# GNN kernel: the gathered rows P are added by VectorE to the scattered rows Q in PSUM, not by TensorE's identity product

## The chip, the cores and the metric

One core of a Trainium2 chip. The metric is the time of one execution on the device, in microseconds (us); the median of three runs of the kernel before is 915.01 us.

## What is computed

Four layers of a graph network over 3125 nodes of 128 features and 53125 edges, sorted by target, all in fp32. Before each layer stands a LayerNorm and a Relu, behind it a residual. The change lies in layer 0, whose messages are:

```python
msg_in = jnp.concatenate([x[src], x[dst], edge_attr], axis=-1)
msgs = jnp.maximum(msg_in @ mW1 + mb1, 0.0) @ mW2 + mb2
agg = jax.ops.segment_sum(msgs, dst, num_segments=num_nodes)
...
agg = agg / jnp.clip(cnt, 1.0)[:, None]
```

The other layers sum over edges without a product per edge, with weight 1, `edge_weight` or a degree factor; the kernel does them as dense products with count and weight matrices.

## The kernel before

`msg_in @ mW1 + mb1` is split by linearity: P = h W1a is computed per node and stored in DRAM (`p_rows`); the source's row of it is gathered per edge. Q = h W1b is computed for a window of 125 nodes, since edges are sorted by target, and is spread over the edges by a product with a matrix of window rows (`sT`), whose last three rows carry the two edge attributes and a one for the bias.

**The prologue** (0 to about 29 us). VectorE makes the LayerNorm's statistics in seven parts, GpSimd the normed rows (L801), TensorE transposes them and makes P, ScalarE evicts P (`read_P`), and SyncE stores each part. VectorE also turns the targets and sources into float (`dst_f`, `src_f`), TensorE transposes them (`edges`), VectorE makes from it the gather's indices (`idx`) and the targets by column (`dstT`). SyncE stores the window rows' source (`dst_row`), the attributes (`ea_rows`) and the edges in order (`edges_in_order`).

**The loop** has 104 turns, one for each quad q of 512 edges. All five engines go through it in an order that is written out by hand, each in its own stream, with semaphores:

- GpSimd (L812 to L825): four gathers of 128 rows for quad q, into one of six buffers `G` (GS = 6); for q of 6 and more it first waits until quad q - 6 was read.
- TensorE: `pre(q+1)` (L1792), for each of four columns an identity product that puts G into PSUM (L1796) and a product of `sT` and Q on top (L1797); `blocks` (L1827, L1829), which build count and weight matrices for the later layers out of bf16 one-hot operands, in two halves; `seg(q)` (L1810), the sum of the messages into a window; `q_window` (L1783); in three of seven turns from q = 27 a piece of layer 0's update (A, U or V).
- ScalarE: `relu(q+1)` (L961), which evicts the messages from PSUM to `R` (three buffers); `rows_off` and `window_rows` (L967, L974), which make `sT`; `read_blocks` (L986, L991), which evict the blocks; pieces of layer 0.
- VectorE, `turn_in_step`: `add` (L1299), the window's sum into ST; `mask_operand`, `weighed_operand`, `lo_operand` (L1322, L1331, L1335) for the blocks; `q_window` (L1306); `onehot` (L1312), four operations; and, in some turns, block degrees (L1381 to L1384, four times from q = 6 to 15) and the pieces of layer 0 (L1406 to L1442).
- SyncE: loads of `dst_row` and `ea_rows` for two quads at a time (`rows_of_two`), stores of the blocks.

**Behind the loop** (from about 603 us) stand the last piece of layer 0 and the dense layers (L1956, L1971).

`bank(0)` and `bank(1)` of PSUM hold the messages of even and odd quads. Names of tiles in the rows: `room` is a large buffer in SBUF that holds G, Qr, sT and the block operands; `g` is g3, which holds `R` and the one-hots; `ps` is PSUM.

Of the kernel before, what the change touches and what calls it, by code (L numbers as in the profile page):

```python
# [5 lines left out]
def gnn_kernel(nc, x_in, src_in, dst_in, ea_in, ew_in, mW1, mb1, mW2, mb2, uW1, ub1, uW2, ub2,  # L6
# [93 lines left out]
    with ctx:  # L100
# [264 lines left out]
        s_pre = sem("messages_in_psum")  # L365
        s_R = sem("messages_ready")
# [187 lines left out]
        def _(sp):  # L554
# [30 lines left out]
            for j in range(NC):  # L585
# [10 lines left out]
            for q0, q1 in ((0, QA), (QA, NQ)):  # L596
                sp.dma_start(win_tab[2 * q0:2 * q1, :].rearrange("(q j) c -> q (j c)", j=2), pw_i[q0:q1, 0:2 * QE])\
                    .then_inc(s_pst, 16)
            sp.dma_start(win_tab[2 * NQ:2 * NQ + 1, 0:2 * (HALO - QE)], pw_i[NQ - 1:NQ, 2 * QE:2 * HALO]).then_inc(s_pst, 16)
# [20 lines left out]
            for q in range(0, TS, 2):  # L620
                rows_of_two(q)

# [153 lines left out]
        def _(pool):  # L776
# [31 lines left out]
            for j in range(NC):  # L808
                normed_rows(j)
            pool.wait_ge(s_ea, 48)  # L810
# [33 lines left out]
            pool.wait_ge(s_pre, NQ)  # L844
# [50 lines left out]
        def _(act):  # L895
# [50 lines left out]
            for j in range(NC):  # L946
# [232 lines left out]
        def _(dve):  # L1179
# [48 lines left out]
            for j in range(NC):  # L1228
# [6 lines left out]
                if j == 3:  # L1235
                    dve.wait_ge(s_src, 48)
                    dve.tensor_copy(src_f, src_l).then_inc(s_srcf, 1)
                if j == 4:
                    dve.wait_ge(s_dst, 48)
                    link(dve.tensor_copy(dst_f, dst_l))  # L1240
# [221 lines left out]
            for n in range(LEAD):  # L1462
                q_window(n)
# [641 lines left out]
```

## Time and profile before

| | |
|---|---|
| median of 3 runs | 915.01 us (914.7 to 918.33) |
| the profiled execution | 917.49 us |
| its span, first to last instruction | 915.6 us |
| TensorE busy (matmuls) | 833.4 us (91%) |
| VectorE busy | 633.4 us (69%) |
| ScalarE busy | 506.6 us (55%) |
| GpSimd busy | 507.5 us (55%) |
| mean granted clock of TensorE | 0.968 |

A row of the page or of the trace names the line, the engine (PE TensorE, DVE VectorE, ACT ScalarE, POOL GpSimd, SPq SyncE's queue), the operation, what it writes and reads, and its shape. [...]

### The profile page before, as it was taken

The numbers are of one execution on the slowest core, as the hardware profiler recorded it, in microseconds if no ns is written. First come the engines' busy times: TensorE is split into PE (matmuls) and PEld (weight loads), VectorE is DVE, ScalarE is ACT, GpSimd is POOL, SyncE is SP. The second block draws the span as 40 slices with busy tenths as digits, with TensorE's granted clock in tenths as the row PEclk, the third lists the DMA queues.
The fourth block names the chain that finished last, engine by engine and source line by source line (L and its number), as shares of the span: only waits on it lengthen the run. The fifth ranks groups of instructions, "written<-read, shape, count | busy, mean of one in ns | idle before, by whom it ended". The sixth has DMA issues, their size and how long they took to land.

```text
span 915.6 us, 18961 instructions
## 1 busy us (share of the span) xinstructions
PE 833.4 (91%) x6949; PEld 777.7 (85%) x6949; DVE 633.4 (69%) x1769; ACT 506.6 (55%) x1006; POOL 507.5 (55%) x495
## 2 busy tenths in 40 slices
PE   5448888798999989999999998999999999999996
PEld 4348878798998989998899998978899888898886
DVE  7449999688798887897978888548742311127663
ACT  5226656575786777786777876634344011114864
POOL 8577777777777777777777777661210000005110
PEclk9769999999999999999999999999999999999999
DMA  6524545867565655565555655482147777686501
GB/s 175 165 80 130 155 157 170 151 200 240 170 206 161 190 167 173 166 204 177 180 172 164 206 179 169 148 258 84 45 180 306 293 298 291 239 293 203 155 24 28
DMA packets 104976, 163.68 MB, mean 179 GB/s; under 512 B 14698, under 2 KB 65425, under 8 KB 104878
## 3 DMA queue, kind: packets, MB, share of 16 engines
q1 hardware_dynamic: 91230, 134.19, 44.5%
q0 software_dynamic: 13648, 28.21, 12.1%
q8 instruction: 59, 0.97, 0.4%
q14 instruction: 39, 0.32, 0.1%
HBM read 107.92 MB, written 54.43 MB: 177 GB/s over the span
## 4 chain that ended last, share of the span: by engine, by line
PE 43%; POOL 37%; issue 11%; DMA 4%; DVE 3%; ACT 1%; SPq 1%; DVEq 0%; POOLq 0%
POOL room L816 36%; PE ps L1971 14%; PE ps L1956 13%; PE ps L1796 3%; DMA room<-p_rows,idx 2%; PE ps L1797 2%; PE ps L1810 2%; PE ps L1940 2%; PE ps L1827 2%; PE ps L1829 2%; PE ps L1731 1%; POOL pair L816 1%; DMA ST<-in_src 0%; ACT h L917 0%; DVE nb L1213 0%
## 5 line engine op out<-in xcount | busy, mean ns | idle before, releaser
L816 POOL DMA_INDIRECT room<-p_rows,idx x416 | 426.5, 1025 | 132.7 <-issue 125.6
L1796 PE MATMUL ps<-room,ident 128*128 128x128 f32 x832 | 175.0, 294 | 49.0 <-DMA room<-p_rows,idx 48.2
L1796 PEld LDWEIGHTS ps<-room,ident 128*128 128x128 f32 x832 | 131.8, 200 | 52.7 <-DMA room<-p_rows,idx 41.7
L1797 PE MATMUL ps<-room 128*128 128x128 f32 x832 | 168.2, 286 | 0.0
L1331 DVE TENSOR_TENSOR room<-room,Wp 128x800 bf16<-128x800 bf16 x294 | 159.2, 570 | 3.4
L1827 PE MATMUL ps<-room 128*128 128x200 bf16 x784 | 159.0, 255 | 0.0
L1829 PE MATMUL ps<-room 128*128 128x100 bf16 x1568 | 158.2, 209 | 0.0
L1829 PEld LDWEIGHTS ps<-room 128*128 128x128 bf16 x1568 | 145.5, 98 | 4.1
L1971 PE MATMUL ps<-room,h 128*128 128x256 f32 (+1 forms) x650 | 133.5, 367 | 0.0
L1797 PEld LDWEIGHTS ps<-room 128*128 128x128 f32 x832 | 133.3, 202 | 0.0
L961 ACT ACTIVATE g<-ps 128x512 f32<-128x512 f32 x104 | 62.1, 598 | 123.1 <-PE ps L1797 123.1
L1971 PEld LDWEIGHTS ps<-room,h 128*128 128x128 f32 x650 | 117.8, 190 | 13.7
L986 ACT ACTIVATE room<-ps 128x400 uint8<-128x400 f32 x196 | 98.1, 500 | 37.0 <-PE ps L1829 30.9
L1810 PE MATMUL ps<-g 128*128 128x128 f32 x832 | 117.5, 285 | 0.7 <-DVE room L1306 0.6
L1956 PE MATMUL ps<-wide_room,parts 128*128 128x512 f32 (+2 forms) x520 | 108.4, 363 | 0.0
L1810 PEld LDWEIGHTS ps<-g 128*128 128x128 f32 x832 | 102.6, 194 | 1.0 <-ACT g L961 1.0
L1956 PEld LDWEIGHTS ps<-wide_room,parts 128*128 128x128 f32 x520 | 88.9, 188 | 14.0
L1312 DVE TENSOR_SCALAR g<-iota,dstT 128x128 f32<-128x128 f32 x416 | 100.6, 319 | 0.0
L991 ACT ACTIVATE room<-ps 128x400 f32<-128x400 f32 x196 | 98.9, 504 | 0.0
L967 ACT ACTIVATE room<-room,npio 125x512 bf16<-125x512 bf16 x104 | 75.8, 729 | 17.7 <-DMA room<-dst_row 17.6
L909 ACT ACTIVATE sd<-mv,eps 128x2 f32<-128x2 f32 (+3 forms) x45 | 13.3, 295 | 130.3 <-DVE mv L1201 130.2
L1827 PEld LDWEIGHTS ps<-room 128*128 128x128 bf16 x784 | 77.6, 99 | 3.9 <-issue 3.6
(195 smaller groups left out, 1077.4 us busy)
## 6 DMA issues: line engine op xcount, KB each, us to landing
weight_blocks<-room SPq DMA_DIRECT2D x49, 800.0 KB
room<-weight_blocks SPq DMA_DIRECT2D x11, 3200.0 KB
room<-dst_row SPq DMA_DIRECT2D x52, 256.0 KB
count_blocks<-room SPq DMA_DIRECT2D x49, 200.0 KB
room<-count_blocks SPq DMA_DIRECT2D x6, 1600.0 KB
room<-p_rows,idx POOLq DMA_INDIRECT x416
first_c<-count_blocks SPq DMA_DIRECT2D x4, 1600.0 KB, 10.6
room<-weight_blocks SPq DMA_DIRECT2D x2, 2000.0 KB
```

What stands on the lines that cost most here:

```text
L816: return pool.indirect_dma_start(to, None, table, bass.IndirectOffsetOnAxis(ap=at, axis=axis))
L986: act.activation(cnt_out[:, u % OUTS, :, at16].rearrange("p h (b w) -> p b h w", w=4), of, ACT.Copy)\
L991: act.activation(w_out[:, u % OUTS, :, at16].rearrange("p h (b w) -> p b h w", w=4), of, ACT.Copy)\
L1312: last = dve.tensor_scalar(oh[:, q % OS, c, :], iota[:, :], dstT[:, q, c:c + 1], None, ALU.is_equal)
L1331: dve.tensor_tensor(mov[:, k, 1 + a, :, :, :], mov[:, k, 0, :, :, :], blocks_of(Wp[:, a, :], u, KCOLS), ALU.mult)
L1796: pe.matmul(to, ident[:, :], G[:, n % GS, c, :], start=True, stop=False)
L1797: last = pe.matmul(to, sT[:, n % TS, 128 * c:128 * c + 128], Qr[:, n % QS, :], start=False, stop=True)
L1810: last = pe.matmul(bank(2 + n % 2, 128), R[:, n % RS, c, :], oh[:, n % OS, c, :], start=c == 0, stop=c == 3)
L1827: pe.matmul(to.rearrange("p (a c) -> p a c", a=2), lo, mov[:, k, 0:2, i, :, t], start=True, stop=False)
L1829: weighed = pe.matmul(to[:, KCOLS:2 * KCOLS], lo, mov[:, k, 1 + a, i, :, t], start=False, stop=a == PARTS - 1)
L1956: last = pe.matmul(to, Hr[:, t, a, :], at[:, k, 0:n], start=a == 0 and t == 0, stop=a == 1 and t == NT - 1)
L1971: last = pe.matmul(bank(dense_bank(j))[:, at:at + 32 * c], h[:, t, :], ring_w[(2 * j + half) % 3][:, 0:c, t, :], start=t == 0, stop=t == N ...
```

## The change

The messages of quad q are summed by VectorE: `message(q)` reads the scattered Q in PSUM and the gathered P in `G`, and writes their sum to `R` in SBUF; ScalarE's Relu then works in place on `R`. TensorE's identity products fall away, four of eight products per quad. A new semaphore `s_sum` stands where `s_pre` or `s_R` stood: the gathers wait for it to refill G, the Relu and `pre` wait for it. The wait for the gather moves from TensorE to VectorE. In `turn_in_step`, `lo_operand` now stands ahead of `onehot`, and `message(q + 1)` is the last of the turn's own operations. In the prologue the conversions of targets and sources stand behind all norms, TensorE's transposes of the sources behind the last P, ScalarE's cast `dst_b` behind the last eviction of P, and SyncE's stores are in another order. VectorE's one-hots stay four operations.

```diff
@@ SyncE @@
                 if j == NC - 2:
-                    sp.wait_ge(s_dr, 2)
-                    sp.dma_start(dst_row, dst_b).then_inc(s_drs, 16)
-            sp.wait_ge(s_eap, 1)
-            sp.dma_start(ea_rows.rearrange("i (q e) -> q i e", e=QE), ea_r).then_inc(s_eas, 16)
-            sp.wait_ge(s_pk, 2)
...
+                    sp.wait_ge(s_eap, 1)
+                    sp.dma_start(ea_rows.rearrange("i (q e) -> q i e", e=QE), ea_r).then_inc(s_eas, 16)
+            sp.wait_ge(s_dr, 2)
+            sp.dma_start(dst_row, dst_b).then_inc(s_drs, 16)
...
             for q in range(0, TS, 2):
                 rows_of_two(q)
+            sp.wait_ge(s_pk, 2)
...
@@ GpSimd @@
+            pool.wait_ge(s_srcf, 1)
             pool.wait_ge(s_ea, 48)
...
                 if q >= GS:
-                    pool.wait_ge(s_pre, q - GS + 1)
+                    pool.wait_ge(s_sum, q - GS + 1)
@@ ScalarE @@
-                if j == NC - 2:
-                    act.wait_ge(s_dr, 1)
-                    act.activation(dst_b, dst_r, ACT.Copy).then_inc(s_dr, 1)
             read_P(NC - 1)
+            act.wait_ge(s_dr, 1)
+            act.activation(dst_b, dst_r, ACT.Copy).then_inc(s_dr, 1)
...
             def relu(q):
-                act.wait_ge(s_pre, q + 1)
-                if q >= RS:
-                    act.wait_ge(s_seg, q - RS + 1)
-                act.activation(R[:, q % RS, :, :], bank(q % 2).rearrange("p (c d) -> p c d", d=D), ACT.Relu)\
+                act.wait_ge(s_sum, q + 1)
+                act.activation(R[:, q % RS, :, :], R[:, q % RS, :, :], ACT.Relu)\
                     .then_inc(s_R, 1)
@@ VectorE @@
+            def message(n):
+                dve.wait_ge(s_pre, n + 1)
+                dve.wait_ge(s_gat[n % GS], 64 * (n // GS + 1))
+                if n >= RS:
+                    dve.wait_ge(s_seg, n - RS + 1)
+                dve.tensor_tensor(R[:, n % RS, :, :], bank(n % 2).rearrange("p (c d) -> p c d", d=D), G[:, n % GS, :, :],
+                                  ALU.add).then_inc(s_sum, 1)
...
                     weighed_operand(u, 2)
+                    lo_operand(u)
                 if q + 2 < NQ:
                     onehot(q + 2)
-                if u < STEPS:
-                    lo_operand(u)
+                if q + 1 < NQ:
+                    message(q + 1)
...
                     onehot(q + 1)
+                    message(q + 1)
                     if q == 1:
                         unpack()
@@ TensorE @@
-                if j == 4:
-                    edges(2, src_f, s_srcf)
             make_P(NC - 1)
+            edges(2, src_f, s_srcf)
             edges(1, dst_r, s_dr)
...
             def pre(n):
                 if n == 0:
                     pe.wait_ge(s_q125, 48)
-                pe.wait_ge(s_gat[n % GS], 64 * (n // GS + 1))
...
                 if n >= 2:
-                    pe.wait_ge(s_R, n - 1)
+                    pe.wait_ge(s_sum, n - 1)
                 for c in range(4):
-                    to = bank(n % 2)[:, 128 * c:128 * c + 128]
-                    pe.matmul(to, ident[:, :], G[:, n % GS, c, :], start=True, stop=False)
-                    last = pe.matmul(to, sT[:, n % TS, 128 * c:128 * c + 128], Qr[:, n % QS, :], start=False, stop=True)
+                    last = pe.matmul(bank(n % 2)[:, 128 * c:128 * c + 128], sT[:, n % TS, 128 * c:128 * c + 128],
+                                     Qr[:, n % QS, :], start=True, stop=True)
                 last.then_inc(s_pre, 1)
```

One turn of the loop on VectorE before, from one add to the next, each with the semaphores it waits for:

```order
L1299 TENSOR_TENSOR ST<-ST,ps 128x128 [waits quad_added,q_window_in_psum]
L1322 TENSOR_TENSOR room<-iota_k,Kt 128x800 [waits weights_in_psum]
L1331 TENSOR_TENSOR room<-room,Wp 128x800 [waits block_masks]
L1306 COPY room<-ps 125x128 [waits messages_in_psum,q_window_in_psum]
L1331 TENSOR_TENSOR room<-room,Wp 128x800 x2
L1312 TENSOR_SCALAR g<-iota,dstT 128x128 [waits quad_in_psum]
L1312 TENSOR_SCALAR g<-iota,dstT 128x128 x3
L1335 TENSOR_TENSOR room<-iota_l,LOt 128x1024
```

The same turn on VectorE with the change (its lines have other numbers):

```order
L1295 TENSOR_TENSOR ST<-ST,ps 128x128 [waits quad_added,q_window_in_psum]
L1326 TENSOR_TENSOR room<-iota_k,Kt 128x800 [waits weights_in_psum]
L1335 TENSOR_TENSOR room<-room,Wp 128x800 [waits block_masks]
L1302 COPY room<-ps 125x128 [waits messages_in_psum,q_window_in_psum]
L1335 TENSOR_TENSOR room<-room,Wp 128x800 x2
L1339 TENSOR_TENSOR room<-iota_l,LOt 128x1024
L1308 TENSOR_SCALAR g<-iota,dstT 128x128 [waits quad_in_psum]
L1308 TENSOR_SCALAR g<-iota,dstT 128x128 x3
L1316 TENSOR_TENSOR g<-ps,room 128x512 [waits quad_in_psum,gathered_1,messages_in_psum]
```

The low operand (`lo_operand`) has moved ahead of the one-hots, and the sum (L1316) is new at the end, with the wait for the gather.

SyncE's queue at the end of the prologue before, from the stores of P to the loads of the first window rows:

```order
L587 DMA p_rows<-room 128x4x128 [waits P_read] x6
L591 DMA dst_row<-room 104x512 [waits dst_in_window]
L587 DMA p_rows<-g 128x128 [waits P_read]
L593 DMA ea_rows<-room 104x2x512 [waits ea_split]
L597 DMA edges_in_order<-room 96x1024 [waits edges_packed]
L597 DMA edges_in_order<-room 8x1024
L599 DMA edges_in_order<-room 1x224
L603 DMA room<-dst_row 128x1024 [waits ea_rows_stored,dst_row_stored,ones_of_windows_made]
```

The same place with the change:

```order
L588 DMA p_rows<-room 128x4x128 [waits P_read] x6
L592 DMA ea_rows<-room 104x2x512 [waits ea_split]
L588 DMA p_rows<-g 128x128 [waits P_read]
L594 DMA dst_row<-room 104x512 [waits dst_in_window]
L598 DMA room<-dst_row 128x1024 [waits ea_rows_stored,dst_row_stored,ones_of_windows_made]
```

The attributes' store stands ahead of the last P rows, the dst_row store behind them, and the edges' stores behind the first loads of window rows.

## Rows read from the trace of the kernel before

**Rows 1.** The page's chain that ended last, by engine and line
```profile
POOL room L816 36%; PE ps L1971 14%; PE ps L1956 13%; PE ps L1796 3%; DMA room<-p_rows,idx 2%; PE ps L1797 2%; PE ps L1810 2%; PE ps L1940 2%; PE ps L1827 2%; PE ps L1829 2%; PE ps L1731 1%; POOL pair L816 1%; DMA ST<-in_src 0%; ACT h L917 0%; DVE nb L1213 0%
```
**Rows 2.** Waits, 150 to 550 us: in total, times, longest us
```profile
POOL room L816 <- issue: 92.1, 302, 0.3
ACT g L961 <- PE ps L1797: 75.5, 69, 5.7
...
PE ps L1796 <- DMA room<-p_rows,idx: 20.4, 11, 3.4
```
**Rows 3.** Groups of instructions by line and shape: xcount | busy us, mean ns | idle before
```profile
L816 POOL DMA_INDIRECT room<-p_rows,idx x416 | 426.5, 1025 | 132.7 <-issue 125.6 <-DMA p_rows<-g 6.2 <-PE ps L1797 0.9
...
L1299 DVE TENSOR_TENSOR ST<-ST,ps 128x128 f32<-128x128 f32 x104 | 29.4, 283 | 67.3 <-PE ps L1783 29.5 <-PE ps L1856 17.2 <-PE ps L1843 10.8
...
L1382 DVE TENSOR_REDUCE degw<-pair 128x7 f32<-128x896 f32 x4 | 4.4, 1089 | 0.1
...
L1425 DVE TENSOR_TENSOR room<-ps,room 128x384 f32<-128x384 f32 x1 | 0.6, 559 | 2.7 <-PE ps L1843 2.7
```
**Rows 4.** Stretches: us, busy us of PE, PEld, DVE, ACT, POOL, granted clock, DMA
```profile
69.00:150.00 81.00, 68.51 (x716) 66.93 (x716) 79.54 (x196) 49.97 (x99) 63.64 (x58) 0.98 0.49 150
150.00:550.00 400.00, 379.50 (x3955) 366.91 (x3954) 339.09 (x1005) 288.55 (x610) 307.33 (x305) 0.98 0.62 183
```
**Rows 5.** TensorE in order of time, 300 to 310 us: start us, us
```profile
300.34 1.12 PE L1810 MATMUL ps<-g 128*128 128x128 f32 x8
...
302.25 0.45 PE L1796 MATMUL ps<-room,ident 128*128 128x128 f32 x2
...
304.10 0.25 PE L1827 MATMUL ps<-room 128*128 128x200 bf16 x1
...
304.82 1.12 PE L1810 MATMUL ps<-g 128*128 128x128 f32 x8
...
310.20 0.45 PE L1810 MATMUL ps<-g 128*128 128x128 f32 x2
```
**Rows 6.** The end of the loop in order of time, GpSimd's last gather and VectorE's last add
```profile
589.70 0.94 POOL L816 DMA_INDIRECT room<-p_rows,idx  x1 [0.30 <-issue]
...
602.38 0.29 DVE L1299 TENSOR_TENSOR ST<-ST,ps 128x128 f32<-128x128 f32 x1 [0.60 <-PE ps L1810]
```
**Rows 7.** Issues of DMAs, GpSimd's of the edge windows: median us from issue to landing
```profile
pair<-edges_in_order,sidx POOLq DMA_INDIRECT x7, 3.2
```
**Rows 8.** ScalarE in order of time, 304 to 305.5 us
```profile
304.30 0.60 ACT L961 ACTIVATE g<-ps 128x512 f32<-128x512 f32 x1 [0.65 <-PE ps L1797]
304.79 0.71 ACT L974 ACTIVATE room<-room,onesr 125x512 f32<-125x512 bf16 x1
```
**Rows 9.** VectorE in order of time, 206 to 306 us
```profile
206.09 0.29 DVE L1299 TENSOR_TENSOR ST<-ST,ps 128x128 f32<-128x128 f32 x1 [1.06 <-PE ps L1843]
...
302.45 0.58 DVE L1322 TENSOR_TENSOR room<-iota_k,Kt 128x800 bf16<-128x800 bf16 x1 [0.19 <-PE ps L1829]
303.06 0.58 DVE L1331 TENSOR_TENSOR room<-room,Wp 128x800 bf16<-128x800 bf16 x1
...
305.52 0.68 DVE L1335 TENSOR_TENSOR room<-iota_l,LOt 128x1024 bf16<-128x1024 bf16 x1
```
**Rows 10.** Stretches around a fall of the granted clock, columns as in rows 4
```profile
453.80:457.20 3.40, 1.42 (x12) 1.42 (x13) 3.37 (x10) 0.83 (x2) 2.75 (x3) 1.00 0.39 111
457.20:460.60 3.40, 3.40 (x23) 3.25 (x22) 0.32 (x1) 2.11 (x5) 2.49 (x4) 0.50 0.22 57
```
**Rows 11.** GpSimd's first gather in order of time
```profile
28.92 1.17 POOL L816 DMA_INDIRECT room<-p_rows,idx  x1 [6.20 <-DMA p_rows<-g]
```
**Rows 12.** Two later gathers of GpSimd in order of time
```profile
206.15 0.94 POOL L816 DMA_INDIRECT room<-p_rows,idx  x1 [0.30 <-issue]
...
303.18 1.27 POOL L816 DMA_INDIRECT room<-p_rows,idx  x1 [0.30 <-issue]
```

More of the change, by code:

```diff
@@ L365, in gnn_kernel @@
         s_pre = sem("messages_in_psum")
+        s_sum = sem("messages_summed")
         s_R = sem("messages_ready")
@@ L589, in _ @@
                 if j == NC - 2:
-                    sp.wait_ge(s_dr, 2)
-                    sp.dma_start(dst_row, dst_b).then_inc(s_drs, 16)
-            sp.wait_ge(s_eap, 1)
-            sp.dma_start(ea_rows.rearrange("i (q e) -> q i e", e=QE), ea_r).then_inc(s_eas, 16)
-            sp.wait_ge(s_pk, 2)
[L596 to L599, printed above, removed]
+                    sp.wait_ge(s_eap, 1)
+                    sp.dma_start(ea_rows.rearrange("i (q e) -> q i e", e=QE), ea_r).then_inc(s_eas, 16)
+            sp.wait_ge(s_dr, 2)
+            sp.dma_start(dst_row, dst_b).then_inc(s_drs, 16)
             def rows_of_two(q):
@@ L621, in _ @@
                 rows_of_two(q)
+            sp.wait_ge(s_pk, 2)
+            for q0, q1 in ((0, QA), (QA, NQ)):
+                sp.dma_start(win_tab[2 * q0:2 * q1, :].rearrange("(q j) c -> q (j c)", j=2), pw_i[q0:q1, 0:2 * QE])\
+                    .then_inc(s_pst, 16)
+            sp.dma_start(win_tab[2 * NQ:2 * NQ + 1, 0:2 * (HALO - QE)], pw_i[NQ - 1:NQ, 2 * QE:2 * HALO]).then_inc(s_pst, 16)
             sp.wait_ge(s_pt, 16 * NC)
@@ L843, in _ @@
             widen_group(1, 0)
-            pool.wait_ge(s_pre, NQ)
+            pool.wait_ge(s_sum, NQ)
             widen_group(1, 1)
@@ L1234, in _ @@
                     norm(0, 0)(j - 1)
-                if j == 3:
-                    dve.wait_ge(s_src, 48)
-                    dve.tensor_copy(src_f, src_l).then_inc(s_srcf, 1)
-                if j == 4:
-                    dve.wait_ge(s_dst, 48)
-                    link(dve.tensor_copy(dst_f, dst_l))
-                    dve.tensor_scalar(dst_r, dst_f[:, 0:QE], sq[0:NQ, 0:1], None, ALU.subtract).then_inc(s_dr, 1)
-                if j == 5:
-                    dve.wait_ge(s_srcf, 1)
-                    dve.scalar_tensor_tensor(pw_i.rearrange("p (e f) -> p e f", f=2)[:, :, 0], dst_f, 4096.0, src_f,
-                                             ALU.mult, ALU.add).then_inc(s_pk, 1)
-            norm(0, 0)(NC - 1)
+            norm(0, 0)(NC - 1)
+            dve.wait_ge(s_dst, 48)
+            link(dve.tensor_copy(dst_f, dst_l))
+            dve.tensor_scalar(dst_r, dst_f[:, 0:QE], sq[0:NQ, 0:1], None, ALU.subtract).then_inc(s_dr, 1)
+            dve.wait_ge(s_src, 48)
+            dve.tensor_copy(src_f, src_l).then_inc(s_srcf, 1)
+            dve.wait_ge(s_srcf, 1)
+            dve.scalar_tensor_tensor(pw_i.rearrange("p (e f) -> p e f", f=2)[:, :, 0], dst_f, 4096.0, src_f,
+                                     ALU.mult, ALU.add).then_inc(s_pk, 1)
             def edges_by_column(n, b, to):
@@ L1463, in _ @@
                 q_window(n)
+            message(0)
             def turn_in_step(q):
@@ L1774, in _ @@
                     make_P(j - 1)
-                if j == 4:
-                    edges(2, src_f, s_srcf)
             make_P(NC - 1)
+            edges(2, src_f, s_srcf)
             edges(1, dst_r, s_dr)
```

## Prediction

> **What bounds the kernel now.** I read the page's chain of waits first. The largest share of the chain that ended last is GpSimd's gather line, 36.1% of the span; the dense layers' matmuls (L1971, L1956) follow with 14.5% and 13.4%, lie behind the loop and are untouched [rows 1]. So the question is the loop over 104 quads, 28.9 to 602.7 us. The waits of its middle, 150 to 550 us, say who sets the pace there: GpSimd's gathers wait for nothing but their own issue (302 times 0.30 us), while ScalarE waits 75.5 us for the messages and TensorE 20.4 us for gathers [rows 2]. A gather takes 1.025 us in the mean plus those 0.30, so four of them make a turn of 5.3 us [rows 2, 3]. The stretches show the other engines beside it: over those 400 us (75 turns) TensorE is busy 379.5, VectorE 339.1, ScalarE 288.6; from 69 to 150 us VectorE is busy 79.5 of 81 [rows 4]. So GpSimd sets the pace in the middle, VectorE has no room at the beginning, and TensorE, from one segment product (L1810) to the next, needs 4.48 us in a turn without a piece of layer 0 (300.34 to 304.82) and 5.38 in the next, which has one (to 310.20) [rows 5]; three of seven turns have one, which makes 4.9 in the mean.
>
> **What goes from TensorE.** Eight passes of the identity product are half of the 1.85 us from L1796 to the next block product [rows 5]: 0.9 us a turn, 93 us in all, leaving turns of 3.6 (4.0 in the mean). On the path it is worth nothing in the middle, because GpSimd's gathers did not wait for TensorE [rows 2]. At the end it may be worth something: the last gather is issued by 590.64, the last add ends at 602.67 [rows 6], and half of these 12 us are TensorE's backlog after a late gather (the other half is worked out under the tail).
>
> **What comes to VectorE.** 104 sums of 128x512 from PSUM and SBUF. The same form takes 283 ns at 128 columns and 559 at 384 [rows 3], so 0.14 us per 128 columns and 0.70 at 512; consecutive operations overlap by about 0.09, which leaves 0.61 us of VectorE each, 63 us in all. From 69 to 150 us nothing covers the 16 of them: +9.8 us of lag, which is under two turns, so the six gather buffers hold it and GpSimd is not stopped, although it now waits for the sum and not for the product. From 150 to 550 us VectorE idles 60.9 us [rows 4] and 75 sums take 45.8; 15.1 us stay, enough to work the lag off if nothing else falls into them. Price of the sums alone: from 0 (all worked off) to +9.8.
>
> **The new hand-over.** The Relu on ScalarE now waits for the sum, which stands at the end of VectorE's turn, and behind the Relu on ScalarE stand the window rows (L974) and the block evictions, for which TensorE's next products wait. I follow the ring at full clock, with operations held back only by their overlap: Relu 0.6, window rows 0.6 [rows 8], scattered products 0.9, block products 0.8, segment product 1.0, Q window 0.2, block products 0.8 [rows 5], hand-overs 0.3: 5.2 us, 6.1 with a piece; then VectorE's mask to sum. Mask to low operand is 3.7 us today [rows 9], with the sum 4.3. The ring spans two turns, so (5.2 + 4.3)/2 = 4.8 us a turn, 5.2 with a piece. That is under GpSimd's 5.3, but hardly. TensorE's wait also changes shape: today it runs ahead and is stopped by a late gather only; now it is stopped once in every turn for about 5.3 - 3.6 = 1.7 us, and longer where VectorE's turn is longer, in 4 turns of block degrees (four operations, the middle ones of 1.09 us [rows 3]) and 11 turns with a residual piece.
>
> **The clock.** In the loop after 69 us the granted clock falls to 0.50 eight times, each time when TensorE has just waited: at 457.2 after it was busy 1.42 of 3.40 us [rows 10]. Seven falls last 3.4 us and one 6.8; in the one shown TensorE was busy all of it. Today that costs TensorE 1.7 us per fall, which its own backlog and GpSimd's pace hide. With the change there are about 8 + 4 + 11 = 23 occasions (late gathers, degrees, residuals); at 1.4 low stretches each, since an idle TensorE does not get the clock back at once, that is 32 against 9 now. In a low stretch the TensorE terms of the ring double (3.7, with a piece 4.6 more): (9.5 + 3.7)/2 = 6.6 to (10.4 + 4.6)/2 = 7.5 us a turn, say 7.0 against 5.3. 3.4 us at that pace lose 3.4 x (1 - 5.3/7.0) = 0.8 us. 23 more make **+19 us**. The bounds: 0, if the clock holds, and 0.50 x 104 turns x (7.0 - 5.3) = +88, if it is low half the time.
> [...]
>
> **Small terms.** (a) The prologue: the first gather, at 28.92, waits 6.20 us for the last P rows to land [rows 11], whose store is issued behind the dst_row store. The dst_row store now stands behind it and ScalarE's cast (L954) after the last P rows, but the ea store with its wait on GpSimd's copy stands ahead. I take -0.6 (from -1.2 to +1.0). rows_of_two comes earlier, the edge windows later; the windows are gathered at 44 us, so both are covered. (b) ScalarE's Relu reads SBUF: 0.71 instead of 0.60 [rows 8], +11 us in all, under its 111 us of idle. (c) Lengthening of gathers. The gather at 303.18 took 1.27 us with VectorE's L1331 (two inputs in SBUF) under way at its start, the one at 206.15, begun during L1299 (PSUM and SBUF), 0.94 [rows 9, 12]. The new sum has the second form: it adds none by itself. But it moves the others against the gathers; 0.085 us is the mean excess over 0.94 [rows 3], and 0.03 more or less of it would be 12 us. I take +2 (from -9 to +12). [...] (d) The tail, with TensorE quick: landing 3.2 [rows 7], sum 0.7, Relu 0.6, segment 1.1, add 0.3 after 590.64 end at 596.5, so at best -6.2; with VectorE partly behind I take -2.
>
> **The sum:** +19 (clock and ring), -0.6, +2, -2, the sums' own lag 0 to 9.8 taken as 1 since the low stretches overlap it: +19.4 us. The profiled execution took 917.5 us with a span of 915.6, 2.5 us above the median of the runs, so 937 by its own time and 934.4 by the median of 915.0. I forecast **935 us**, slower by 2.2%. A measurement of this kernel tells 0.5%, 4.6 us, from no change.
>
> **Rivals.**
> A. *The cover holds.* The clock falls no oftener than now: -0.6 + 2 - 2 - 4 (more of the tail) to +6 (lag left over): 910 to 921 us. For it: 1.7 us of wait in 5.3 leaves TensorE busy 68% of a turn, and the stretch in which it is least busy today, 68.5 of 81 us, has a granted clock of 0.98 [rows 4]. Against it: the long turns, and a ring with 0.1 to 0.5 us of room.
> B. *Faster, by GpSimd.* The pace is the gathers'. If the new order (low operand next to the weighed ones, then one-hots, sum and add, 1.6 us in which nothing has two inputs in SBUF) lets three of four gathers start unblocked, the excess falls from 0.085 to about 0.06: 416 x 0.025 = -10 us, with -4 of the tail at most and -0.6 of the prologue: 900 to 910 us. It decides if gathers stay under 1.00 us in the mean and the clock holds. Against it: VectorE's operations with two SBUF inputs are as many as before.
> C. *The clock stays low for long runs,* since at the low level TensorE itself bounds the ring and waits between its products keep it from recovering: a quarter to a half of the loop at 7.0 us a turn, +44 to +88 us, 955 to 1005 us. For it: one of the eight falls lasted twice as long. Against it: the other seven did not.
> D. That the change does not do what it says can be excluded: the order shows it on all engines.
>
> **How the numbers follow.** Forecast (925 to 955) 0.56, A 0.22, B 0.12, C 0.10. B is faster; of A 0.18 lies within 0.5% (910.4 to 919.6), 0.02 below and 0.02 above. So faster 0.14, same 0.18, slower 0.68. The range 908 to 960 leaves out most of C and most of B; the likeliest case's own is 925 to 955.
>
> **What would show it.** Right: gathers still wait for issue alone, loop end near 620 us instead of 602.7; over 20 low stretches of the clock between 69 us and the loop's end, most of them after the degree and residual turns; TensorE waiting for ScalarE's Relu or window rows in nearly every turn; VectorE's mask waiting longer for the weighed products. The sum at 0.70 us. Wrong: a clock row as today with the loop's end within 5 us of 602.7 (A), gathers under 1.00 us (B), GpSimd waiting for sums (C).

## The result, and the profile after

The changed kernel takes **947.56 us** in the median of four runs (946.15 to 948.36), the kernel before 914.94 beside it: ratio on record 1.0378, 95% interval 1.0343 to 1.0414. (The quotient of the two medians is 1.0357, inside that interval.) It is slower by 3.6 to 3.8%. The forecast was 935 with a range of 908 to 960. The profiled execution took 948.01 us with a span of 946.2, 30.6 more than the span before.

Where the 30.6 us lie: I compared the end of the same quad's add (VectorE's last step of a quad) in both traces. At quad 1 the changed kernel is 0.6 us behind, at quad 17 18.6 us, at quad 28 21.6, at quad 98 26.2, at the loop's end 26.0 (628.72 against 602.67). So three fifths are lost before 172 us and never won back, and about 4.6 us more are lost behind the loop. Below, the *lag* of a run at a quad is how much later that quad's add ends than in the kernel before.

The page's chain that ended last, second line (answers to [rows 1]):

```profile
PE ps L1976 14%; PE ps L1961 14%; PE ps L1801 12%; PE ps L1815 11%; PE ps L1832 8%; PE ps L1834 8%; PE ps L1790 2%; DMA room<-dst_row 2%; PE ps L1945 2%; POOL room L818 1%; PE ps L1848 1%; POOL h L802 1%; PE ps L1739 1%; PE ps L1853 1%; DMA x<-in_x 1%
```

GpSimd's gather line had 36% of it and has 1%; TensorE's lines of the loop (L1801 scattered products, L1815 segment product, L1832 and L1834 blocks) have 39%. GpSimd no longer ends last. The waits of 150 to 550 us (answers to [rows 2]; us in total, times, longest):

```profile
ACT g L960 <- DVE g L1316: 119.6, 70, 4.9
POOL room L818 <- issue: 87.5, 287, 0.3
...
PE ps L1801 <- issue: 78.5, 51, 4.6
DVE room L1326 <- PE ps L1834: 17.4, 32, 5.3
...
POOL room L818 <- DVE g L1316: 5.6, 3, 4.1
```

The Relu (L960) waits 119.6 us for the sum (L1316), TensorE 78.5 us in front of its scattered products, whose releaser the profile does not name; the timelines below show it. TensorE waits there in 51 of the 73 turns of these 400 us. GpSimd hardly waits for sums. The groups (answers to [rows 3]; count, busy us, mean ns, idle before):

```profile
L818 POOL DMA_INDIRECT room<-p_rows,idx x416 | 442.6, 1064 | 138.4 <-issue 125.6 <-DMA p_rows<-g 7.2 <-DVE g L1316 5.6
...
L1316 DVE TENSOR_TENSOR g<-ps,room 128x512 f32<-128x512 f32 x104 | 70.8, 681 | 19.4 <-DMA room<-p_rows,idx 9.8 <-PE ps L1801 9.6
L1339 DVE TENSOR_TENSOR room<-iota_l,LOt 128x1024 bf16<-128x1024 bf16 x98 | 66.8, 682 | 0.0
L960 ACT ACTIVATE g<-g 128x512 f32<-128x512 f32 x104 | 65.5, 630 | 190.8 <-DVE g L1316 190.7
```

The sum takes 0.681 us (forecast 0.70). A gather takes 1.064 us instead of 1.025: 416 of them are 16 us. The stretches (answers to [rows 4], same columns):

```profile
69.00:150.00 81.00, 50.70 (x479) 48.73 (x480) 74.64 (x178) 40.09 (x81) 63.62 (x58) 0.86 0.39 121
150.00:550.00 400.00, 315.60 (x3199) 298.07 (x3199) 364.49 (x1028) 270.82 (x579) 306.94 (x290) 0.95 0.59 176
```

In the first, VectorE is busy less than before (74.6 against 79.5 of 81 us) though it has more to do: it waits. Why is seen after a turn with block degrees (the first row is the last of its four degree operations). VectorE, then ScalarE, then TensorE, 99 to 112 us:

```profile
99.63 1.09 DVE L1388 TENSOR_REDUCE degw<-pair 128x7 f32<-128x896 f32 x1
...
103.22 0.68 DVE L1339 TENSOR_TENSOR room<-iota_l,LOt 128x1024 bf16<-128x1024 bf16 x1
103.82 0.95 DVE L1308 TENSOR_SCALAR g<-iota,dstT 128x128 f32<-128x128 f32 x4
104.61 0.68 DVE L1316 TENSOR_TENSOR g<-ps,room 128x512 f32<-128x512 f32 x1
...
109.05 0.68 DVE L1316 TENSOR_TENSOR g<-ps,room 128x512 f32<-128x512 f32 x1
111.21 0.29 DVE L1295 TENSOR_TENSOR ST<-ST,ps 128x128 f32<-128x128 f32 x1 [1.48 <-issue]
111.93 0.64 DVE L1326 TENSOR_TENSOR room<-iota_k,Kt 128x800 bf16<-128x800 bf16 x1 [0.43 <-PE ps L1834]
```

```profile
105.32 0.63 ACT L960 ACTIVATE g<-g 128x512 f32<-128x512 f32 x1 [4.92 <-DVE g L1316]
105.86 0.70 ACT L973 ACTIVATE room<-room,onesr 125x512 f32<-125x512 bf16 x1
```

```profile
101.83 0.25 PE L1834 MATMUL ps<-room 128*128 128x100 bf16 x2
106.66 2.05 PE L1801 MATMUL ps<-room 128*128 128x128 f32 x8 [4.58 <-issue]
...
109.83 1.12 PE L1815 MATMUL ps<-g 128*128 128x128 f32 x8
```

The sum ends at 105.29, the Relu at 105.95, the window rows at 106.56, and only then, at 106.66, TensorE begins, after 4.58 us of nothing. It now has two turns' work in front of it, part of it at the low clock: the eight passes of L1801 take 2.05 us here, at a granted clock of 0.50, and 1.13 at 331.58, at 1.00. (The eight are four products: L1801 stands on the page with 832 matmul records, and its line runs four times for each of 104 quads, 416 times.) VectorE, done at 109.73, waits 1.48 us for the next window's sum and 0.43 for the blocks. So each long turn of VectorE stops TensorE, and TensorE's late start then stops VectorE.

Of TensorE's granted clock: from 69 us to the loop's end it falls to 0.50 16 times, in all for 20 stretches of 3.4 us. (Before the change it is 7 times and 8 stretches; the prediction counted one too many, nine of them.) Around one of the falls:

```profile
355.60:359.00 3.40, 1.15 (x14) 1.02 (x11) 3.33 (x12) 2.22 (x5) 2.65 (x3) 1.00 0.18 49
359.00:362.40 3.40, 3.40 (x24) 3.27 (x23) 2.81 (x8) 2.89 (x8) 2.63 (x3) 0.50 0.51 161
```

### The profile page after: what moved, and what is told of

Its sections match the earlier page's. It is cut to its first block, busy times and chain, and to the rows that moved or that the text cites. A ratio compares the mean times of both kernels' runs of the same rounds, so it can differ in the third digit from the quotient of the medians.

```text
span 946.2 us, 17403 instructions
## 1 busy us (share of the span) xinstructions
PE 768.0 (81%) x6117; PEld 703.2 (74%) x6117; DVE 686.7 (73%) x1873; ACT 501.5 (53%) x1006; POOL 524.1 (55%) x495
## 4 chain that ended last, share of the span: by engine, by line
PE 75%; issue 14%; DMA 4%; DVE 3%; POOL 3%; ACT 1%; SPq 0%; ACTq 0%; DVEq 0%; POOLq 0%
PE ps L1976 14%; PE ps L1961 14%; PE ps L1801 12%; PE ps L1815 11%; PE ps L1832 8%; PE ps L1834 8%; PE ps L1790 2%; DMA room<-dst_row 2%; PE ps L1945 2%; POOL room L818 1%; PE ps L1848 1%; POOL h L802 1%; PE ps L1739 1%; PE ps L1853 1%; DMA x<-in_x 1%
## 5 line engine op out<-in xcount | busy, mean ns | idle before, releaser
L818 POOL DMA_INDIRECT room<-p_rows,idx x416 | 442.6, 1064 | 138.4 <-issue 125.6
L1801 PE MATMUL ps<-room 128*128 128x128 f32 x832 | 128.3, 302 | 135.4 <-issue 130.5
L1801 PEld LDWEIGHTS ps<-room 128*128 128x128 f32 x832 | 110.4, 207 | 144.7 <-issue 144.7
L1832 PE MATMUL ps<-room 128*128 128x200 bf16 x784 | 165.0, 261 | 5.8 <-ACT room L990 5.8
L960 ACT ACTIVATE g<-g 128x512 f32<-128x512 f32 x104 | 65.5, 630 | 190.8 <-DVE g L1316 190.7
L1834 PE MATMUL ps<-room 128*128 128x100 bf16 x1568 | 164.6, 213 | 0.0
L1834 PEld LDWEIGHTS ps<-room 128*128 128x128 bf16 x1568 | 150.1, 101 | 5.3
L1815 PE MATMUL ps<-g 128*128 128x128 f32 x832 | 126.5, 299 | 0.0
L1815 PEld LDWEIGHTS ps<-g 128*128 128x128 f32 x832 | 111.2, 208 | 0.8 <-ACT g L960 0.3
L1832 PEld LDWEIGHTS ps<-room 128*128 128x128 bf16 x784 | 79.4, 101 | 10.1 <-ACT room L985 6.2
L1316 DVE TENSOR_TENSOR g<-ps,room 128x512 f32<-128x512 f32 x104 | 70.8, 681 | 19.4 <-DMA room<-p_rows,idx 9.8
L966 ACT ACTIVATE room<-room,npio 125x512 bf16<-125x512 bf16 x104 | 74.6, 718 | 16.8 <-DMA room<-dst_row 16.8
L840 POOL TENSOR_TENSOR parts<-g,parts 128x512 fp32r<-128x512 f32 x5 | 6.4, 1271 | 126.8 <-ACT parts L1084 126.8
```

Source lines behind the costliest of these rows:

```text
L818: return pool.indirect_dma_start(to, None, table, bass.IndirectOffsetOnAxis(ap=at, axis=axis))
L966: act.activation(off_row[0:WIN, q % 2, :], row_bc[0:WIN, q % TS, :], ACT.Abs, bias=npio[0:WIN, 0:1])\
L1801: last = pe.matmul(bank(n % 2)[:, 128 * c:128 * c + 128], sT[:, n % TS, 128 * c:128 * c + 128], Qr[:, n % QS, :], start=True, stop=True)
L1815: last = pe.matmul(bank(2 + n % 2, 128), R[:, n % RS, c, :], oh[:, n % OS, c, :], start=c == 0, stop=c == 3)
L1832: pe.matmul(to.rearrange("p (a c) -> p a c", a=2), lo, mov[:, k, 0:2, i, :, t], start=True, stop=False)
L1834: weighed = pe.matmul(to[:, KCOLS:2 * KCOLS], lo, mov[:, k, 1 + a, i, :, t], start=False, stop=a == PARTS - 1)
```

## The experiments

At the result I saw three candidates: VectorE's time (theory V), the hand-over from VectorE through ScalarE to TensorE (R), and TensorE's clock (C). A fourth, the order of VectorE's turn and its hold on the gathers (G), came out of the first four runs. Each ratio is against the kernel before on the same chip in the same hour, whose medians were 914.4 to 915.3; "gather" is the page's mean, the adds are ends of VectorE's L1299 form in the profiled execution (before: quad 17 at 153.4, quad 98 at 583.7), "loop end" is the end of the last add, and "low" the number of 3.4 us stretches at 0.50 that begin between 69 us and the loop's end.

| run | median us | ratio, 95% interval | gather ns | last gather | add 17 | add 98 | loop end | low |
|---|---|---|---|---|---|---|---|---|
| before | 914.9 | | 1025 | 590.6 | 153.4 | 583.7 | 602.7 | 8 |
| the change | 947.6 | 1.0378, 1.0343 to 1.0414 | 1064 | 611.9 | 172.0 | 610.0 | 628.7 | 20 |
| load_only | 920.3 | 1.0066, 1.0040 to 1.0092 | 1036 | 595.6 | 163.3 | 585.3 | 603.5 | 8 |
| handover_only | 944.7 | 1.0324, 1.0276 to 1.0372 | 1083 | 614.8 | 165.9 | 604.6 | 624.6 | 6 |
| filler | 940.0 | 1.0270, 1.0222 to 1.0317 | 1068 | 613.3 | 171.6 | 604.7 | 623.5 | 11 |
| rows_first | 934.3 | 1.0195, 1.0146 to 1.0244 | 1077 | 611.7 | 166.9 | 594.9 | 619.3 | 23 |
| order_only | 940.7 | 1.0278, 1.0254 to 1.0301 | 1087 | 616.5 | 153.3 | 606.2 | 625.1 | 14 |
| handover_lo_last | 941.0 | 1.0277, 1.0245 to 1.0310 | 1016 | 597.5 | 167.7 | 603.1 | 623.0 | 5 |
| lo_last | 946.5 | 1.0344, 1.0295 to 1.0392 | 1018 | 605.6 | 170.9 | 611.2 | 629.0 | 20 |
| onehots_last | 935.7 | 1.0206, 1.0166 to 1.0246 | 1081 | 613.6 | 167.9 | 598.0 | 619.4 | 18 |
| rows_first_lo_last | 928.5 | 1.0151, 1.0114 to 1.0188 | 1012 | 592.6 | 169.4 | 592.4 | 610.0 | 19 |
| sum_early | 920.0 | 1.0056, 1.0037 to 1.0076 | 1039 | 596.3 | 164.2 | 580.4 | 602.0 | 20 |
| last_six | 914.9 | 1.0002, 0.9980 to 1.0025 | 1025 | 590.1 | 153.1 | 578.8 | 596.6 | 5 |
| three_cures | 912.5 | 0.9979, 0.9959 to 0.9999 | 1018 | 588.2 | 154.2 | 576.7 | 594.5 | 6 |

### load_only: VectorE's work without the rest

```diff
# the kernel before, in add(q)
+if q < NQ - 2:
+    dve.tensor_tensor(G[:, q % GS, :, :], <bank(2 + q % 2, 128), four times>, G[:, q % GS, :, :], ALU.add).then_inc(s_load, 1)   # GpSimd waits for s_load, where it waited for s_pre, to refill G
 dve.tensor_tensor(ST[:, at:at + 128], ST[:, at:at + 128], bank(2 + q % 2, 128), ALU.add)
```

> The kernel before, with VectorE's extra work and nothing else of the change: in front of each quad's add one more addition of 128x512 from PSUM and SBUF (102 of them), whose result nobody reads. TensorE keeps its identity products, the Relu waits for the products as before, the prologue is as before. Theory V (VectorE has no time left: in the changed kernel it is busy or waiting for its own blocks from 66 us on, its sums add 10 us before 166 us and are never worked off): most of the loss is here, 930 to 945 us, with 12 to 20 us of lag at the 18th add. Theory R (the loss is the hand-over: the Relu and the window rows behind it wait for the end of VectorE's turn): 915 to 922, the cover of GpSimd's pace holds. Theory C (the loss is TensorE's clock, because TensorE idles in every turn): 915 to 922, the clock falling 8 to 10 times in the loop after 69 us.

The same amount of work costs 0.66%, and in the profiled execution 1.3 us. The group shows that it is the same work, and the stretch 150 to 550 us that VectorE is fuller than in the changed kernel (378.05 against 364.49):

```profile
L1302 DVE TENSOR_TENSOR room<-ps,room 128x512 f32<-128x512 f32 x102 | 69.3, 679 | 34.8 <-PE ps L1789 16.6
```

```profile
150.00:550.00 400.00, 374.49 (x3908) 362.13 (x3908) 378.05 (x1077) 285.01 (x603) 307.86 (x300) 0.98 0.61 179
```

The lag at quad 17 is 9.9 us (163.3 - 153.4), and at quad 98 1.6: it is worked off. So VectorE's time alone does not make the loss: theory V falls.

### handover_only: the wait without the work

```diff
# the kernel before
+message(n): the waits for s_pre and s_gat, then dve.tensor_copy(turn_mark[:, n:n + 1], iota[:, 0:1]).then_inc(s_sum, 1)
+relu(q): act.wait_ge(s_sum, q + 1)      # beside s_pre
+GpSimd waits for s_sum, where it waited for s_pre, to refill G
+VectorE's turn: weighed operands, low operand, one-hots, message
```

> The kernel before, with the hand-over and nothing else of the change: at the place of the sum VectorE copies one column (128x1) when products and gathered rows are there, and the Relu waits for that too; low operand ahead of the one-hots as in the change. TensorE keeps its identity products, so the part of the ring on TensorE is 0.9 us longer than in the changed kernel. Theory R: 935 to 955 us, as in the changed kernel or worse. Theory V: 918 to 928 (a copy costs VectorE some 0.1 us a turn, and its early lag is 2 to 4 us). Theory C: 915 to 925, with no more falls of the clock than before.

944.7: a copy of one column in the sum's place costs nearly what the change costs, with all of TensorE's products as before the change and the clock at 6 low stretches. But its gathers are 1083 ns, although VectorE has less to do than in load_only. This run had two parts of the change in it, the wait and the order of VectorE's turn, so it could not tell them apart; order_only and handover_lo_last do.

### filler: TensorE's eight passes put back where it idles

```diff
# the changed kernel, end of TensorE's turn
+if q + 2 < NQ:
+    for c in range(4):
+        pe.matmul(bank(q % 2)[:, 128 * c:128 * c + 128], ident[:, :], ident[:, :], start=True, stop=True)
```

> The changed kernel, with TensorE's eight passes per quad put back as work that nobody reads: four products of the identity with itself into the bank of the messages just summed, issued at the end of TensorE's turn, where it would otherwise idle 1.7 us. Theory C: the clock falls as often as in the kernel before (8 to 10 times after 69 us in the loop, now 14), and 10 to 20 us of the 33 come back: 928 to 938. Theory V: the clock falls less often, but VectorE was waiting 17 us for blocks in the middle and 6 us before 166 us in all; at most 5 to 8 us come back: 940 to 948. Theory R: 945 to 955, since TensorE's part of the ring gets longer in the turns in which it is late.

7.5 us come back, by the medians; in the profiled execution 9.3: the loop ends 5.2 us sooner, and the part behind it takes 313.3 us instead of 317.5 (before: 312.9), where two low stretches at 632 us are gone (3.1 us of the 4.1; the rest is a shorter wait for the degrees). From 260 us to the end of the loop the clock does not fall once (9 times without the filler). Before 260 us it has 11 low stretches, as many as the changed kernel there, so what came back is the price of the other low stretches and not of all: some 8 us in the profiled execution, 3.1 of them behind the loop. Extra work on TensorE makes the changed kernel faster. As a test between the theories this run decides less: 940.0 lies just outside what C expected (928 to 938), at the edge of what V expected (940 to 948) and below what R expected (945 to 955).

### rows_first: ScalarE's order

```diff
# the changed kernel, ScalarE's turn
-relu(q + 1)
 window_rows(q + 2)
+relu(q + 1)
```

> The changed kernel, with ScalarE's window rows of quad q+2 ahead of its Relu of quad q+1, so that TensorE's scattered products wait for VectorE's sum no longer through ScalarE's order. Theory R: the ring loses the Relu and the window rows, 1.2 us in two turns: 925 to 938. Theory V: 943 to 948, since VectorE is not served sooner than it can work. Theory C: 940 to 948, the clock somewhat better since TensorE's work is spread.

934.3, 13 us less, with more low stretches of the clock than without the move (23), so not through the clock. The lag at quad 17 falls from 18.6 to 13.5. Now the loop ends 7.6 us behind the last gather (16.9 in the changed kernel, 12.0 before). I took GpSimd, with gathers of 1077 ns, for the next limit; rows_first_lo_last tests it.

### order_only: the low operand ahead of the one-hots, in the kernel before

```diff
 weighed_operand(u, 2)
+lo_operand(u)
 onehot(q + 2)
-lo_operand(u)
```

> The kernel before with one thing of the change: VectorE's low operand (128x1024, two inputs in SBUF) ahead of the one-hots instead of behind them. No sum, no new wait. Theory G (a gather that begins while the low operand runs is held to the end of the first one-hot behind it, 0.50 us in the mean instead of 0.24, and the gathers pace this kernel): gathers 1.05 to 1.08 us in the mean, last gather 600 to 612, 925 to 934 us. Theory R (the hand-over alone costs, the order nothing): gathers 1.02 to 1.03, 911 to 919 us.

One moved line and nothing else costs 25.5 us (2.8%), as much as the hand-over, and more than I expected (925 to 934 us, gathers of at most 1080 ns). The last gather ends 25.9 us later, and GpSimd's gathers still wait for their own issue alone, but for 2.1 us behind TensorE. GpSimd, then VectorE, of this run:

```profile
290.36 0.94 POOL L816 DMA_INDIRECT room<-p_rows,idx  x1 [0.30 <-issue]
291.60 1.47 POOL L816 DMA_INDIRECT room<-p_rows,idx  x1 [0.30 <-issue]
```

```profile
290.60 1.05 DVE L1331 TENSOR_TENSOR room<-room,Wp 128x800 bf16<-128x800 bf16 x2
291.57 0.69 DVE L1335 TENSOR_TENSOR room<-iota_l,LOt 128x1024 bf16<-128x1024 bf16 x1
292.17 0.95 DVE L1312 TENSOR_SCALAR g<-iota,dstT 128x128 f32<-128x128 f32 x4
```

The low operand begins at 291.57 and ends at 292.26; the gather begins at 291.60 and ends at 293.07, 0.81 us behind the end of the low operand. The same of lo_last, where the one-hots stand between:

```profile
332.53 0.94 POOL L818 DMA_INDIRECT room<-p_rows,idx  x1 [0.30 <-issue]
333.78 1.01 POOL L818 DMA_INDIRECT room<-p_rows,idx  x1 [0.30 <-issue]
```

```profile
332.50 1.03 DVE L1308 TENSOR_SCALAR g<-iota,dstT 128x128 f32<-128x128 f32 x4
333.30 0.68 DVE L1339 TENSOR_TENSOR room<-iota_l,LOt 128x1024 bf16<-128x1024 bf16 x1
```

Here the gather begins 0.48 us into the low operand and ends again 0.81 us behind its end: it loses 0.07 us, not 0.53. Counted over the run, in order_only 74 gathers begin within the low operand, 72 of them in its first 0.2 us, and take 0.49 us more than 0.94 in the mean; before, 59 begin within it, 58 of them 0.4 us or more after its start, with 0.20 us more. This is no chance: a gather that was held by the first weighed operand ends 0.81 us behind that one's end, and the next begins 0.30 later, 1.1 us behind it; the window's copy and two more weighed operands take as long, and in the new order the low operand begins then. Of the gathers directly ahead of these 74, 52 were held in this way.

### handover_lo_last: the wait alone

```diff
# handover_only, VectorE's turn
-lo_operand(u)
 onehot(q + 2)
+lo_operand(u)
 message(q + 1)
```

> The run handover_only with the low operand back behind the one-hots (the copy of one column stays last in VectorE's turn), so that it has the hand-over without the order. Theory R: 933 to 945 us, nearly as handover_only (944.7), with 15 us or more of lag at the add of quad 28. Theory G alone: gathers 1.03 us and 916 to 924. If both hold: gathers near 1.03 and still 928 to 940, the loop ending 15 us or more after the last gather instead of 9.8.

941.0 with gathers of 1016 ns, so the hand-over costs 26 us too (2.8%) without the new order and without the sum's work. The loop ends 25.5 us behind the last gather. The lag is 14.3 us at quad 17 and 19.4 at quad 98, with 5 low stretches: neither VectorE's time nor the clock is needed for it. The part behind the loop is 3.6 us longer. For 15.7 us GpSimd waits for the copies, but since the loop ends so long behind the last gather, that is not what holds it.

### lo_last and onehots_last: one cure at a time

```diff
# lo_last: VectorE's turn of the changed kernel
-lo_operand(u)
 onehot(q + 2)
+lo_operand(u)
 message(q + 1)
```

> The changed kernel with the low operand behind the one-hots, as before the change; the sum stays last. Theory G: gathers fall from 1.063 to 1.03 us, the last gather comes 12 us sooner. Theory R: the ring is as long as it was, so the loop's end moves by 5 us at most: 941 to 949 us, with the loop ending 25 us or more after the last gather. If the order were the main cause, 930 to 936.

```diff
# onehots_last: VectorE's turn of the changed kernel
 lo_operand(u)
-onehot(q + 2)
 message(q + 1)
+onehot(q + 2)
```

> The changed kernel with the sum directly behind the low operand and the one-hots of quad q+2 last in VectorE's turn: VectorE's work is the same, the sum comes 0.87 us sooner after the mask, and what follows the low operand reads PSUM. Theory G: the low operand lengthens a gather by 0.24 us instead of 0.50, gathers 1.03 to 1.04 us. Theory R: the part of the ring on VectorE is 3.4 us instead of 4.3, the lag at the add of quad 28 falls from 21.6 to under 12 us. Both together: 920 to 932 us. Theory V (VectorE's time alone): 942 to 948.

lo_last: the gathers fall to 1018 ns and the loop ends where it did (629.0 against 628.7). The last gather ends only 6.3 us sooner, not 12, since GpSimd now waits 23.1 us for sums. The gathers' lengthening does not bind in the changed kernel; the hand-over binds, and lies some 9 us above it (the loop ends at 619.3 and 619.4 in rows_first and onehots_last, which shorten the hand-over alone). onehots_last is 12 us faster through the earlier sum, less than expected: 935.7 for 920 to 932, with a lag at quad 28 of 14.4 us for one under 12. That the gathers would fall to 1.03 to 1.04 as well was wrong: 1081 ns. Here it is not what stands behind the low operand that decides, but what stands in front of it.

### rows_first_lo_last and sum_early: both cures, and the sum earlier

```diff
# rows_first_lo_last: rows_first with VectorE's turn of lo_last
# sum_early: rows_first with this turn of VectorE
 weighed_operand(u, 2)
-lo_operand(u)
+message(q + 1)
 onehot(q + 2)
-message(q + 1)
+lo_operand(u)
```

> The changed kernel with both cures at once: ScalarE's window rows ahead of the Relu (as in rows_first, 934.3) and VectorE's low operand behind the one-hots (as in lo_last, 946.5). Two limits lie at about the same time, each worth some 26 us alone (order_only and handover_lo_last): the gathers' pace, and the hand-over. If so, neither cure alone shows its worth and both together do: gathers 1.015 to 1.03 us, last gather at 588 to 598, 918 to 928 us. If the limits were one and the same, or VectorE's time were the last word: 932 to 938.

> As rows_first_lo_last, and the sum moved ahead of the one-hots (VectorE: weighed operands, sum, one-hots, low operand): mask to sum 2.8 us instead of 4.3, the low operand still last, a form that reads PSUM behind the weighed operands. If the hand-over still binds in rows_first_lo_last, this one is 4 to 10 us faster than it: 912 to 922, lag at the add of quad 17 of 10 to 12 us as in load_only. If VectorE's time binds there, they are within 3 us of each other. Gathers 1.01 to 1.05 us, since the place of the operations against them is new; above 1.05 the gathers bind and it is 925 or more.

928.5 and 920.0, as two limits foretell (the first just above its range of 918 to 928): the low operand's old place gains 5.7 us on rows_first, where it had gained 1.1 on the changed kernel. sum_early has the change's work, its order apart, at 0.56% above the kernel before. Its lag is 10.8 us at quad 17, the 9.9 of load_only, and worked off by quad 70. It has 20 low stretches, as many as the changed kernel, and is 4.7 us slower than the kernel before with them.

### last_six and three_cures: can it win?

```diff
# last_six: the kernel before; for n of 98 and more no identity product, sum on VectorE as in the change (after lo_operand)
# three_cures: last_six and
+if q >= BEGIN:
+    dve.tensor_copy(turn_mark[:, q:q + 1], iota[:, 0:1])     # behind lo_operand
+for c in range(14):                                          # TensorE, behind the loop
+    pe.matmul(bank(0)[:, 128 * (c % 4):128 * (c % 4) + 128], ident[:, :], ident[:, :], start=True, stop=True)
```

> The kernel before, order and prologue as before, with the sum on VectorE for the last six quads alone (98 to 103), where TensorE has a backlog of some 6 us after a late gather and VectorE is free: TensorE saves 0.9 us a quad, each message pays the sum's 0.7 us once on the way to the Relu. If TensorE's backlog sets the loop's end there: 2 to 4 us faster than before (0.2 to 0.4%), loop end 599 to 601 instead of 602.7. If the last gather's landing and the chain behind it set it: within 1 us of before, or 1 us slower.

> last_six (sum on VectorE for quads 98 to 103, otherwise the kernel before) with two additions. (1) From quad 27 on VectorE copies one column (128x1) directly behind the low operand, so that a gather held by the low operand is let go before the layer-0 work with two inputs in SBUF, which in the kernel before holds it 0.33 us longer. If that is the rule: gathers 1.01 to 1.015 us instead of 1.025 as in handover_lo_last and lo_last, last gather 585 to 587 instead of 590, 4 us less. If the low gathers of those runs came from the sum's or the hand-over's place instead: 1.02 to 1.03 and nothing gained. (2) Fourteen products of the identity with itself, 3.1 us, after the loop, where TensorE waits 3.5 us for the last degrees in last_six and its clock then falls for 3.4 us. If the idle time brings the clock down: no low stretch between 590 and 610 us, 1.7 us less. Both: 906 to 911 us (0.5 to 1% faster than before). Only one: 910 to 914. None: 914 to 917.

last_six ends the loop 6.1 us sooner (2 to 4 were expected) and is not faster (1.0002; its span of 913.1 is 2.5 below the one of before, but that one's execution lay 2.5 above its median). TensorE of this run behind the loop, and the granted clock there:

```profile
599.75 0.88 PE L1859 MATMUL ps<-ST,w_m 128*128 128x384 f32 x2 [3.50 <-DMA rest<-degrees]
...
601.40 4.14 PE L1973 MATMUL ps<-wide_a,parts 128*128 128x512 f32 x10
```

```profile
601.40:605.00 3.60, 3.60 (x10) 2.83 (x10) 2.08 (x9) 1.17 (x3) 0.00 (x0) 0.53 1.11 358
```

The degrees' load, issued at 595.44, lands at 599.7, so 2.2 of the 6.1 us go there (3.9 are left at 599.75 against 603.63), and a low stretch takes 1.6 more. three_cures fills that wait. In it the same ten passes take 2.59 us at a granted clock of 1.00, no stretch is low between 590 and 610, and the dense layers begin 6.6 us sooner than before; the gathers are 1018 ns, short of the 1010 to 1015 expected. 4.6 us of this are left at the end of the span. Its ratio is 0.9979, 0.9959 to 0.9999: 0.2% faster than the kernel before, hardly more than can be told, and the expected 906 to 911 was missed (912.5 is what was expected if only one of the two additions worked). The 2 us that its dense part is longer are not explained.

## Why the prediction was right, and where it was not

The sign and the range were right; the middle was 12.6 us too low. The sum had the wrong terms in it: +19 us for the clock, which measured some 8, and nothing for the hand-over outside the clock, which measured 26. Without the clock's term the forecast would have been 915, so that it came out slower at all, and in range, is in part luck.

- **What bounded the kernel before**: right. order_only lengthens the gathers by 62 ns, 26 us over 416, and the kernel loses 25.5.
- **What goes from TensorE, worth nothing in the middle**: right, and less than nothing: put back as idle work it wins 7.5 us.
- **What comes to VectorE**: right in its parts. 0.681 us for 0.70; a lag of 9.9 us at quad 17 for 9.8; worked off later; GpSimd not stopped. Price alone 1.3 us by the profile, 6 by the medians, forecast 1.
- **The new hand-over**: here a step failed: "4.8 us a turn, 5.2 with a piece. That is under GpSimd's 5.3". The mechanism and its parts were as followed (Relu, window rows, then TensorE; in the rows at 105 us), but the ring was reckoned with VectorE's bare turn of 4.3 us. What VectorE does between a sum and the next add (pieces, degrees) stands in the ring too. Before quad 20 the turn after each of the four degree turns takes 6.0 to 6.7 us instead of 4.44: together that is 7.7 us of the lag of 18.6 at quad 17, beside the 9.9 that the sums alone bring (load_only). From quad 28 to 98 a turn of the changed kernel takes 5.39 us in the mean (5.32 before) and 6.0 to 6.7 once in seven, at the residual's place, so the lag is not worked off as it is in load_only. Forecast loss outside the clock: none. Measured with the wait alone: 26 us.
- **The clock**: "32 against 9 now", at 0.8 us each +19. Measured: 20 against 8, and some 8 us that the filler brought back, 3.1 of them behind the loop, where no term stood. That +19 came near the loss is chance. That waits stand ahead of the falls held: in the 3.4 us ahead of each of the 16 TensorE was busy at most 1.42 us (before: at most 1.47). "An idle TensorE does not get the clock back at once" held too: the four falls that lasted two stretches had TensorE busy 0.81 to 1.55 us of the first 3.4, the twelve that lasted one 3.14 or more (before: 2.25 in the one of two, 3.4 in the others). But the share was lower, 1.25 stretches a fall and not 1.4, and the falls were 16, not 23. The places were right for twelve of them: the eight falls from 280 to 540 us are 37.5 us apart but for one, a period of seven turns, and those at 106.4, 123.5, 143.9 and 164.4 us come behind the turns with degrees, whose last reductions begin from 99.6 to 159.2. The falls at 79.1, 178.1, 202.0 and 611.6 lie at neither. The trace has 20 low stretches of 3.4 us in 560.
- **Small terms.** The prologue: the first gather begins between 28.3 and 29.6 us in the seven profiles with the new prologue and between 28.3 and 29.3 in the seven with the old, so it is worth nothing that can be seen; it was not run by itself. The Relu from SBUF takes 0.63 us, not 0.71, and is covered. The lengthening of the gathers, taken as +2 with -9 to +12, is +16 us, and 26 in order_only: outside its bounds. Both halves of "it adds none by itself. But it moves the others against the gathers" were right; what failed is the size put on the second, because what moved the gathers was the low operand's new place, which the prediction had listed under a possible gain. In order_only the 74 gathers that began within the low operand took 0.49 us more than 0.94 in the mean. The tail: the loop ends 16.9 us behind the last gather, not sooner; that is the hand-over's lag.
- **The rivals**: A would have been 910 to 921. sum_early comes to that time, 920.0, once VectorE's and ScalarE's turns are put in another order, though not by A's condition, since it has 20 low stretches. B said that the new order would free the gathers; it does the opposite. C did not come: the longest low run after 69 us is two stretches.
- **The signs**: gathers waiting for issue alone, nearly (5.6 us of sums beside it); loop end 628.7, not near 620; 20 low stretches, not over 20; TensorE waiting behind the sum, right, but in 51 of 73 turns of the middle and not in nearly every one; the mask waiting longer, wrong in the middle (17.4 us against 18.0), with its longest wait 5.3 us instead of 0.4.

How the 30.6 us of span come together: the hand-over with VectorE's load brings 26.0 to the loop's end, of which the clock has about 5 (filler). The gathers' lengthening costs nothing as long as that binds. It shows where the hand-over is shortened: rows_first and onehots_last still end the loop at 619.3 and 619.4, 17 us behind the kernel before and 6 to 8 us behind the last gather, and the low operand's old place takes 9.3 us off rows_first's loop (610.0). Behind the loop the degrees' load adds 1.6 us and a low clock 3.1.

## What to carry to other kernels

Where a step moves to an engine that is nearly full, reckon the ring through it with all that this engine does between two such steps, not with the bare turn; here the wait cost 26 us by itself and the work 1 to 6. Place a handed-over result as early as its inputs allow, and on the engine behind it put what others wait for ahead of what only waits: these two moves and one operand's place took the same change from +32.6 to +4.7 us. Look at two limits at once: of two that cost 26 us each, removing one by itself showed 1 us (lo_last).

## What was not expected of the hardware

- A gather of GpSimd that began while VectorE ran a weighed operand, whose inputs both lie in SBUF, ended 0.82 us after that operand's end. In the kernel before, 73 gathers began in a weighed operand, more than 0.06 us after its start and more than 0.12 us ahead of its end: all 73 ended 0.812 to 0.823 us behind it. Of 67 that began in a weighed operand's last 0.12 us, 64 took 0.94 to 0.96 us and three, held by the next operation, 1.33 to 1.35. The one-hots, whose inputs lie in SBUF too but which are short, did the same (26 of 27: 0.81 to 0.83). Here a gather begins 0.30 us behind the end of the one ahead of it, so a hold also sets where in VectorE's turn the next one begins, and one moved line (order_only) changed the 416 of them by 62 ns in the mean.
- In the kernel before, the hold passed from the low operand to the next operation when that was one of layer 0 in fp32 with both inputs in SBUF (17 of 18 gathers ended 1.15 to 1.16 us behind the low operand), not from one bf16 weighed operand to the next (0.82, 36 of 36). With a copy of one column behind the low operand (three_cures) 42 of 43 gathers ended 0.81 to 0.94 us behind it, and the gathers took 1018 ns in the mean instead of 1025.
- An operation with one input in PSUM, the sum, did not hold a gather: 55 that began while the sum of the changed kernel ran alone took 0.944 us in the mean and 0.956 at most.
